# Attention with experts: half of the rotary projections replaced by row swaps through DMA

## The chip, the cores and the metric

The kernel runs on the 8 cores of one Trainium2 chip. The metric is the device time in microseconds of the slowest core. Each core has TensorE (PE; its weight loads are shown as PEld), VectorE (DVE), ScalarE (ACT), GpSimd (POOL) and SyncE (SP), which here only issues DMAs.

## The reference

The input is x, 2 x 1024 tokens of 128 features in float32. xn is its layer norm. The output is x plus two terms computed from xn.

```python
q = xn @ wq.T                      # 16 heads of 64
latent = xn @ w_kv_down.T          # 64 wide
k, v = latent @ w_k_up.T, latent @ w_v_up.T
q = q * cos + rotate_half(q) * sin # the same for k
probs = softmax(q @ k.T / 8 + causal)
attention = (probs @ v) merged over heads @ wo.T
combine = routing weights: sigmoid gates, 2 of 4 groups, 4 of 16 experts
experts = sum_e combine[e] * (silu(xn @ expert_up[e]) @ expert_down[e])
shared = silu(xn @ shared_up) @ shared_down
out = x + attention + experts + shared
```

`rotate_half` swaps the two halves of a head's 64 values and changes the sign of one.

## The kernel before, in words

Each core takes one of the two sequences and every fourth query row of it (256 rows), and all 1024 keys. The rows are 8 chunks of 32. Heads are taken in four quads of four, n = 0 to 3. A step u handles one quad and two chunks, a short and a long one, whose causal lengths add up to 9 blocks of 128 keys; there are four steps to a quad and U = 16 in all. For chunk pairs the order is (3,4), (2,5), (1,6), (0,7) in even quads and the reverse in odd ones.

The loop counter is k, from -1. Each engine has its own loop over k with a fixed order by hand. In iteration k TensorE does `scores(k + 1)` (L430), `project(k - 4)` (L463, values times output weights, by head), `fill(k, 0)`, `weigh(k - 3)` (L453, probabilities times latents) and `fill(k, 1)`. VectorE does `row_max(k + 1, 0)` (L785), `fill(k, 0)`, `turn_probs(k)` (L794, a transpose by 32 x 32 blocks; called turn k below), `fill(k, 1)` and `row_max(k + 1, 1)`. ACT does the exponentials (L606) and copies and scales PSUM (L549). Scores of step u wait for the maxima of step u - 2 and, in part, u - 1 (`max_done`), for the quad's queries and their swapped copy (`in_q`), and for both pairs of keys (`keys_pool`).

`fill` is where other work is laid in, by step and slot (0 or 1):

- Rotary queries and keys of quads 1 to 3. The weights come in two orders, as they are and with the two halves swapped, so TensorE makes both q and its swapped form, and no row has to move. A quad is five pieces: z = 0 the queries (`project_queries`, L319), z = 1 to 4 the keys (`project_keys`, L329: pair 0 plain and swapped, pair 1 plain and swapped). Each piece uses the same two PSUM banks 6 and 7 and is followed by one VectorE product with the cosines or sines (L744, L768) before TensorE may write the next. `pieces_at` puts them at steps -1, 0, 1 for quad 1, at 3, 4, 5 for quad 2 and at 7, 8, 9 for quad 3.
- POOL adds cosine and sine products: `combine` (L927) gives the queries, `make_keys` (L941) the keys of a pair, in iterations in which the piece's number is 0, 2 or 4.
- SP then swaps the upper and the lower 64 rows of the queries (`swap_queries`, L270, two DMAs).
- The routing runs in small operations that pass between VectorE (`route_scores` to `route_inverse`, in iterations -1 to 4) and POOL (`route_groups` to `route_weights`, iterations 0 to 4, behind that iteration's rotary sum). POOL also casts `sel` in iteration 3 (L1023), ahead of `route_chosen`.
- At (5, 1) TensorE transposes the routing weights (L506) and waits for `comb_done`. In step 6 it spreads them over the hidden columns (`spread`, L476), and VectorE multiplies (`gate`, L860): gate 0 at (6,0), gates 1 and 2 at (6,1), gate 3 at (7,0). Quad 3's first piece waits for all four gates, since they use the same banks.
- `expert_down` (L488) in ten parts, two in each of iterations 10 to 14.

SP issues in order. In step u the four DMAs of `exchange(u)` (L280, `turned` to `probT`, 144 KB each) wait for turn u and, from u = 4, for an earlier `weigh`. `swap_queries(n)` stands ahead of `exchange` of step 4(n - 1). The loads of all weights and tables are issued at the start.

POOL's order in iteration k: rotary sums, the cast (k = 3), the routing stage, and `add_rows(k - 4)` (L1005) from k = 8 on. ACT's `scale_rows(u)` waits for `added` of an earlier step from u = 6 on.

## Time and profile before

| | |
|---|---|
| median of 3 runs | 126.16 us (125.79 to 126.63) |
| profiled execution | 127.39 us |
| its span on the slowest core (core 4) | 125.3 us |
| spans of the cores | 120.3 to 125.3 us |
| mean granted TensorE clock by core | 0.944 (core 4) to 1.000 (core 6) |
| DMA traffic of core 4 | 17.99 MB, mean 144 GB/s |

The span runs from the first to the last instruction of the core; the execution has some 2.1 us around it. Rows of the trace give a start, a length and what an engine waited for before. PE rows of one group overlap, as matmuls are pipelined; a group's length runs from its first start to its last end. The engines' busy times lie beside each other and don't add up to the span.

### The profile page before, as it was taken

Reading aid. Unit: us, or ns where it says so; the run is one execution under the profiler, and the core shown is the slowest. Engines: PE = TensorE matmul, PEld = TensorE weight load, DVE = VectorE, ACT = ScalarE, POOL = GpSimd, SP = SyncE. Lnnn points to the kernel's source line nnn. Section 1 sums busy time; section 2 is a strip of 40 time slices with the busy share of each in tenths; the row PEclk is TensorE's granted clock in tenths of the full one; section 3 lists DMA queues with packets and bytes.
Section 4 is the critical chain, followed back from the end, with each engine's and each line's share of the span. In section 5 each row is a group of like instructions: output and inputs, shape, how many; then the busy total and the mean of one; then the engine's idle time right before and its main releaser. Section 6 shows DMA issues by size and latency. Waiting matters only on the chain.

```text
span 125.3 us, 3491 instructions; the slowest of 8 cores (120.3 to 125.3 us)
## 1 busy us (share of the span) xinstructions
PE 108.0 (86%) x1386; PEld 68.2 (54%) x1386; DVE 83.5 (67%) x197; ACT 53.9 (43%) x142; POOL 39.1 (31%) x54
## 2 busy tenths in 40 slices
PE   6939989986999919999986689999999999949991
PEld 5717745564545406645444464545757757739660
DVE  0298625735799887899998839998566477750001
ACT  3116273262143613626458151715625735841550
POOL 5000348400418251484770004184702201220220
PEclk9995999989999995999999999999899999985999
DMA  1999999990122544738436720855555645738301
GB/s 28 269 299 300 305 275 248 288 322 39 40 49 50 138 84 109 187 63 219 106 87 143 168 66 6 188 138 144 124 132 128 159 92 131 181 82 214 94 5 42
DMA packets 13888, 17.99 MB, mean 144 GB/s; under 512 B 1968, under 2 KB 10800, under 8 KB 13872
## 3 DMA queue, kind: packets, MB, share of 16 engines
q1 hardware_dynamic: 13440, 17.40, 53.4%
q10 hardware_dynamic: 432, 0.37, 1.1%
q8 instruction: 11, 0.18, 0.6%
q14 instruction: 5, 0.04, 0.1%
HBM read 7.14 MB, written 0.13 MB: 58 GB/s over the span
## 4 chain that ended last, share of the span: by engine, by line
PE 58%; DVE 20%; issue 10%; ACT 6%; DMA 4%; DVEq 0%
PE ps L430 12%; PE ps L453 10%; PE ps L329 9%; PE ps L319 8%; PE ps L463 7%; DVE prod_k L768 5%; DVE turned L794 5%; PE ps L356 4%; DMA xin<-xq 4%; PE ps L488 3%; DVE prod L744 3%; ACT scaled L549 2%; DVE prob L785 2%; ACT prob L606 2%; PE ps L303 1%
## 5 line engine op out<-in xcount | busy, mean ns | idle before, releaser
L606 ACT ACTIVATE prob<-prob,negmax 128x512 f32<-128x512 f32 (+7 forms) x32 | 24.5, 770 | 9.0 <-DVE negmax L785 9.0
L794 DVE STREAM_TRANSPOSE turned<-prob 128x1152 f32<-128x1152 f32 x16 | 22.0, 1374 | 8.6 <-ACT prob L606 8.5
L785 DVE CUSTOM_DVE_ANT_0 prob<-ps,mask 128x512 f32<-128x512 f32 (+7 forms) x32 | 23.6, 742 | 2.6 <-PE ps L430 2.5
L430 PE MATMUL ps<-kx,qx 64*32 64x384 f32 (+3 forms) x256 | 22.0, 455 | 2.9 <-DVE negmax L785 2.6
L453 PE MATMUL ps<-probT,lat 128*64 128x128 f32 x288 | 22.3, 295 | 2.0 <-ACT scaled L549 1.6
L453 PEld LDWEIGHTS ps<-probT,lat 128*64 128x64 f32 x288 | 18.8, 146 | 7.6 <-issue 7.6
L329 PE MATMUL ps<-latT,wk_sb 64*64 64x512 f32 (+1 forms) x160 | 17.6, 525 | 2.3 <-DVE prod L744 1.3
L941 POOL TENSOR_TENSOR kx<-prod_k 128x1024 f32<-128x1024 f32 x6 | 14.2, 2372 | 15.6 <-DVE prod_k L768 15.6
L430 PE MATMUL ps<-kx,qx_swap 64*32 64x256 f32 (+3 forms) x224 | 18.2, 429 | 0.0
L768 DVE TENSOR_TENSOR prod_k<-ps,rope_k 128x1024 f32<-128x1024 f32 x12 | 14.7, 1225 | 1.9 <-PE ps L329 1.9
L1005 POOL TENSOR_TENSOR acc<-acc,scaled 128x256 f32<-128x256 f32 x10 | 7.3, 731 | 24.8 <-ACT scaled L549 24.8
L549 ACT ACTIVATE scaled<-ps,rden 128x128 f32<-128x128 f32 x24 | 7.4, 364 | 17.6 <-PE ps L463 17.6
L430 PEld LDWEIGHTS ps<-kx,qx 64*32 64x32 f32 x256 | 8.0, 109 | 12.3 <-issue 10.6
L927 POOL TENSOR_TENSOR qx<-prod 128x512 f32<-128x512 f32 x4 | 5.1, 1272 | 25.7 <-DVE prod L744 25.7
L319 PE MATMUL ps<-xT,wq_sb 128*128 128x256 f32 x32 | 10.7, 493 | 1.4 <-issue 1.0
L463 PE MATMUL ps<-mix,oT 128*32 128x128 f32 (+1 forms) x256 | 11.2, 281 | 0.7 <-ACT oT L549 0.7
L319 PEld LDWEIGHTS ps<-xT,wq_sb 128*128 128x128 f32 x32 | 7.7, 253 | 4.1 <-issue 2.1
L549 ACT ACTIVATE oT<-ps 128x256 f32<-128x256 f32 (+2 forms) x20 | 6.2, 332 | 7.8 <-PE ps L453 7.8
L463 PEld LDWEIGHTS ps<-mix,oT 128*32 128x32 f32 (+1 forms) x256 | 6.1, 109 | 5.3 <-issue 3.8
L754 DVE TENSOR_TENSOR prod_k<-ps,rope_k 128x512 f32<-128x512 f32 x8 | 5.2, 686 | 5.7 <-PE ps L329 5.7
L329 PEld LDWEIGHTS ps<-latT,wk_sb 64*64 64x64 f32 x160 | 4.5, 131 | 7.3 <-DVE prod L744 2.4
L909 DVE TENSOR_TENSOR final<-xin,ps 128x256 f32<-128x256 f32 x1 | 0.4, 422 | 11.1 <-PE ps L518 11.1
(103 smaller groups left out, 122.0 us busy)
## 6 DMA issues: line engine op xcount, KB each, us to landing
probT<-turned SPq DMA_DIRECT2D x64, 144.0 KB, 2.8
rope_k<-c_rope_k SPq DMA_DIRECT2D x4, 256.0 KB, 9.3
qx_swap<-qx SPq DMA_DIRECT2D x8, 128.0 KB, 2.9
up<-e_up SPq DMA_DIRECT2D x1, 640.0 KB, 8.1
down<-e_down SPq DMA_DIRECT2D x1, 640.0 KB, 10.3
wq_sb<-wq SPq DMA_DIRECT2D x2, 256.0 KB, 7.2
wk_sb<-wk SPq DMA_DIRECT2D x2, 256.0 KB, 8.1
wv_sb<-wv SPq DMA_DIRECT2D x2, 256.0 KB, 5.8
```

Source lines behind the costliest of these rows:

```text
L319: last = nc.tensor.matmul(ps[:, PIECE_BANK + pair, t * NQ:(t + 1) * NQ], wq_sb[:, n, pair, t, :], xT[:, 0:NQ], start=True, stop=True)
L329: last = nc.tensor.matmul(ps[to:to + HD, bank + g, 0:tokens.stop - tokens.start], wk_sb[rows, 4 * n + 2 * pair + i, t, :], latT[rows, tokens],
L430: last = nc.tensor.matmul(places[CHUNK * h:CHUNK * (h + 1), at:at + width], (qx, qx_swap)[g][n % 2][row:row + HD, h // 2, c * CHUNK:(c + 1 ...
L453: last = nc.tensor.matmul(ps[half, out_bank(u), r * P:(r + 1) * P], lat[:, TOKEN_BLOCKS.index(kb), :], probT[s][:, :, place(u, r, kb), :], ...
L463: last = nc.tensor.matmul(ps[CHUNK * h:CHUNK * (h + 1), out_bank(u), (2 + r) * D:(3 + r) * D], oT[u % 2][rows, r, CHUNK * h:CHUNK * (h + 1 ...
L549: return nc.scalar.activation(dst, src, ACT.Copy, scale=scale)
L606: nc.scalar.activation(score_sb(u, r), score_sb(u, r), ACT.Exp, bias=negmax[:, col:col + 1], scale=-1.0, accum_out=den[:, col:col + 1]).th ...
L768: nc.vector.tensor_tensor(prod_k[pair][:, t].rearrange("p g (h n) -> p g h n", h=2), ps[:, PIECE_BANK:PIECE_BANK + 2, :].rearrange("p g (h ...
L785: nc.vector.tensor_tensor_reduce(score_sb(u, r), score_ps(u, r), score_mask(u, r), -HD ** -0.5, 3e38, ALU.add, ALU.min, accum_out=negmax[: ...
L794: nc.vector.transpose(turned[u % SLOTS][:].rearrange("p b i n -> p i b n"), prob[u % 2][:].rearrange("p (i b n) -> p i b n", i=BLOCKS, b=4 ...
L941: nc.gpsimd.tensor_tensor(kx[n % 2][:, pair], prod_k[pair][:, 0], prod_k[pair][:, 1], ALU.add).then_inc(keys_pool, 1)
L1005: nc.gpsimd.tensor_tensor(chunk_pair(u), chunk_pair(u), scaled[u % 2][:], ALU.add).then_inc(added, 1)
```

## The change

- For quads 1 to 3 only the plain weights are projected: one matmul per pair for the queries instead of two, two key pieces instead of four. The weights of the swapped order are kept for quad 0 alone.
- VectorE makes the same five products per quad from them. The product with the sines is made in unswapped rows (`z % 2`: the sine product of a pair comes first now), and the two key products of a pair read the same PSUM.
- The sine product changes rows by DMA: the queries in `q_turned`, the keys in `k_turned`, in two DMAs each, from odd to even partitions and back (the two halves of a head lie on alternate partitions). SP issues them: in step 2u = slot_of(n) `turn_queries` and `turn_keys` of pair 0, behind `exchange(u)`; a step later `swap_queries` and `turn_keys` of pair 1, again behind the exchange.
- POOL's `combine` and `make_keys` also wait for these DMAs (`in_q_turned`, `in_k_turned`).
- The sines change sign in the table, and quad 0 subtracts where it added.
- Places, counted as 2u + slot: products of quad 1 at -2 to 2 and of quad 2 at 6 to 10 as before; of quad 3 at 16 to 20, one step later (steps 8, 9, 10). Projections stand at 0, 1 and 3 behind a quad's first place.
- `spread` 0 and 1 at (6, 0), 2 and 3 at (7, 0); gates 0 and 1 at (6, 1), 2 and 3 at (7, 1).
- `expert_down` from (10, 1) to (15, 0), one part to a slot.

```diff
+def products_before(n, z):
     return (FIRST_PIECES + (n - 1) * PIECES if n else 0) + z
-def pieces_at(u, slot):
-
-    n, at = (u + 1) // PER_QUAD + 1, 2 * ((u + 1) % PER_QUAD) + slot
-    if n >= QUADS or u < -1 or at >= PIECES:
-        return []
-    return [(n, at)]
+def projections_before(n, z):
+
+    return (FIRST_PIECES + (n - 1) * 3 if n else 0) + z
+def slot_of(n):
+
+    return (0, -2, 6, 16)[n]
+def products_at(u, slot):
+
+    return [(n, z) for n in range(1, QUADS) for z in range(PIECES) if slot_of(n) + (0, 1, 2, 3, 4)[z] == 2 * u + slot]
+def projections_at(u, slot):
+
+    return [(n, z) for n in range(1, QUADS) for z in range(3) if slot_of(n) + (0, 1, 3)[z] == 2 * u + slot]
...
+            def turn_queries(n):
+
+                sp.wait_ge(rope_dve, products_before(n, 1))
+                for i in range(2):
+                    sp.dma_start(q_turned[bass.ds(i, HD, step=2)],
+                                 prod[bass.ds(1 - i, HD, step=2), :, 1, :]).then_inc(in_q_turned, 16)
+            def turn_keys(n, pair):
+
+                sp.wait_ge(rope_dve, products_before(n, 2 * pair + 2))
+                if n >= 2:
+                    sp.wait_ge(keys_pool, keys_made(n - 1, pair))
+                for i in range(2):
+                    sp.dma_start(k_turned[pair][bass.ds(i, HD, step=2)],
+                                 prod_k[pair][bass.ds(1 - i, HD, step=2), 1]).then_inc(in_k_turned[pair], 16)
...
-            for u in range(U):
-                for n in queries_swapped_before(u):
-                    swap_queries(n)
-                exchange(u)
+            for u in range(-1, U):
+                if u >= 0:
+                    exchange(u)
+                for n in range(1, QUADS):
+                    at = 2 * u - slot_of(n)
+                    if at == 0:
+                        turn_queries(n)
+                        turn_keys(n, 0)
+                    elif at == 2:
+                        swap_queries(n)
+                        turn_keys(n, 1)
...
             def project_piece(n, z):
-                pe.wait_ge(rope_dve, pieces_before(n, z))
-                if (n, z) == (QUADS - 1, 0):
-                    pe.wait_ge(gated, ECH // 2)
                 if z == 0:
+                    pe.wait_ge(rope_dve, products_before(n, 0))
+                    if n == QUADS - 1:
+                        pe.wait_ge(gated, ECH // 2)
                     project_queries(n)
                 else:
-                    project_keys(n, (z - 1) // 2, (z - 1) % 2, PIECE_BANK, slice(0, KHALF))
+                    pe.wait_ge(rope_dve, products_before(n, 2 * z - 1))
+                    project_keys(n, z - 1, 0, PIECE_BANK, slice(0, KHALF))
...
-                if u == SPREAD_AT:
-                    spread(2 * slot)
-                    spread(2 * slot + 1)
-                if U - 6 <= u <= U - 2:
-                    expert_down(2 * (u - U + 6) + slot)
+                if slot == 0 and u in (SPREAD_AT, SPREAD_AT + 1):
+                    spread(2 * (u - SPREAD_AT))
+                    spread(2 * (u - SPREAD_AT) + 1)
+                if (U - 6, 1) <= (u, slot) <= (U - 1, 0):
+                    expert_down(2 * (u - U + 6) + slot - 1)
...
-                dve.wait_ge(rope_pe, pieces_before(n, z) + 1)
-                pair, t = (z - 1) // 2, (z - 1) % 2
+                pair, t = (z - 1) // 2, z % 2
+                dve.wait_ge(rope_pe, projections_before(n, pair + 2))
...
-                if (u, slot) == (SPREAD_AT, 0):
-                    gate(0)
-                if (u, slot) == (SPREAD_AT, 1):
-                    gate(1)
-                    gate(2)
+                if slot == 1 and u in (SPREAD_AT, SPREAD_AT + 1):
+                    gate(2 * (u - SPREAD_AT))
+                    gate(2 * (u - SPREAD_AT) + 1)
...
+                pool.wait_ge(in_q_turned, STACK * n)
                 if n >= 2:
                     pool.wait_ge(scores_done, PER_QUAD * (n - 1))
-                nc.gpsimd.tensor_tensor(qx[n % 2][:], prod[:, :, 0, :], prod[:, :, 1, :], ALU.add).then_inc(rot_done, 1)
+                nc.gpsimd.tensor_tensor(qx[n % 2][:], prod[:, :, 0, :], q_turned[:], ALU.add).then_inc(rot_done, 1)
...
-                pool.wait_ge(rope_dve, pieces_before(n, 2 * pair + 3))
+                pool.wait_ge(rope_dve, products_before(n, 2 * pair + 3))
+                pool.wait_ge(in_k_turned[pair], STACK * n)
                 if n >= 2:
                     pool.wait_ge(scores_done, PER_QUAD * (n - 1))
-                nc.gpsimd.tensor_tensor(kx[n % 2][:, pair], prod_k[pair][:, 0], prod_k[pair][:, 1],
+                nc.gpsimd.tensor_tensor(kx[n % 2][:, pair], prod_k[pair][:, 0], k_turned[pair][:],
                                         ALU.add).then_inc(keys_pool, 1)
```

## Rows read from the trace of the kernel before

**Rows 1.** Busy time of TensorE over the whole span (the page's first part)
```profile
PE 108.0 (86%) x1386; PEld 68.2 (54%) x1386; DVE 83.5 (67%) x197; ACT 53.9 (43%) x142; POOL 39.1 (31%) x54
```

**Rows 2.** Windows by step: stretch, length, busy us of each engine (instructions), PEclk, DMA share, GB/s
```profile
33.55:39.32 5.77, 5.51 (x65) 2.83 (x64) 5.67 (x15) 2.71 (x6) 2.08 (x1) 1.00 0.21 48
...
69.72:76.84 7.12, 6.08 (x83) 3.88 (x83) 4.65 (x9) 2.56 (x8) 0.99 (x1) 1.00 0.36 83
...
95.94:100.50 4.56, 4.36 (x75) 3.20 (x74) 2.91 (x7) 2.51 (x7) 0.74 (x1) 1.00 0.62 145
```

**Rows 3.** Timeline of TensorE: start us, us, engine, line, operation, count, [idle before <-releaser]
```profile
46.55 0.59 PE L430 MATMUL ps<-kx,qx 64*32 64x512 f32 x1 [2.59 <-DVE negmax L785]
...
63.66 0.28 PE L506 MATMUL ps<-identb,comb 128*128 128x128 bf16 x2 [0.52 <-DVE prod_k L768]
...
72.54 1.97 PE L319 MATMUL ps<-xT,wq_sb 128*128 128x256 f32 x8 [0.96 <-issue]
...
81.07 1.09 PE L329 MATMUL ps<-latT,wk_sb 64*64 64x512 f32 x8
```

**Rows 4.** Timeline of VectorE, the same columns
```profile
37.08 1.37 DVE L794 STREAM_TRANSPOSE turned<-prob 128x1152 f32<-128x1152 f32 x1
...
48.91 0.21 DVE L837 MAX8 top<-route 128x8 f32<-128x16 f32 x2
...
52.59 1.37 DVE L794 STREAM_TRANSPOSE turned<-prob 128x1152 f32<-128x1152 f32 x1
...
60.29 0.18 DVE L853 TENSOR_REDUCE route<-route 128x2 f32<-128x32 f32 x1
...
68.69 1.25 DVE L860 TENSOR_TENSOR hid<-hid,ps 128x512 f32<-128x512 f32 x2
...
74.54 1.23 DVE L744 TENSOR_TENSOR prod<-ps,rope_q 128x1024 f32<-128x1024 f32 x1 [2.10 <-PE ps L319]
...
75.68 1.37 DVE L794 STREAM_TRANSPOSE turned<-prob 128x1152 f32<-128x1152 f32 x1
...
86.19 1.37 DVE L794 STREAM_TRANSPOSE turned<-prob 128x1152 f32<-128x1152 f32 x1
```

**Rows 5.** Groups by line: names, shapes, count, busy us, mean ns, idle before <-releasers
```profile
L606 ACT ACTIVATE prob<-prob,negmax 128x512 f32<-128x512 f32 (+7 forms) x32 | 24.5, 770 | 9.0 <-DVE negmax L785 9.0
...
L941 POOL TENSOR_TENSOR kx<-prod_k 128x1024 f32<-128x1024 f32 x6 | 14.2, 2372 | 15.6 <-DVE prod_k L768 15.6
```

**Rows 6.** Timeline of SP's queue: DMAs issued one behind the other
```profile
53.99 2.48 SPq L280 DMA_DIRECT2D probT<-turned  x4
...
79.85 1.19 SPq L270 DMA_DIRECT2D qx_swap<-qx  x2
```

**Rows 7.** DMA issues: engine, count, KB each, median us from issue to landing
```profile
probT<-turned SPq DMA_DIRECT2D x64, 144.0 KB, 2.8
```

**Rows 8.** Windows of 1 us around a swap, an exchange and a wait of TensorE
```profile
34.00:35.00 1.00, 1.00 (x36) 0.41 (x24) 0.90 (x6) 0.25 (x1) 0.00 (x0) 1.00 0.85 197
...
41.40:42.40 1.00, 1.00 (x11) 0.83 (x8) 0.69 (x1) 0.34 (x2) 0.00 (x0) 1.00 0.90 219
...
47.20:48.20 1.00, 1.00 (x21) 0.33 (x5) 0.60 (x1) 0.76 (x4) 0.00 (x0) 0.50 0.88 218
```

**Rows 9.** Timeline of POOL, the same columns as rows 3
```profile
52.76 1.28 POOL L927 TENSOR_TENSOR qx<-prod 128x512 f32<-128x512 f32 x1 [1.34 <-DVE prod L744]
...
53.98 1.04 POOL L1023 CAST sel<-sel_raw 128x1024 bf16<-128x1024 f32 x1
...
60.95 0.24 POOL L988 TENSOR_TENSOR route<-route 128x32 f32<-128x32 f32 x1 [0.55 <-DVE route L855]
...
62.84 0.21 POOL L995 CAST comb<-route 128x32 bf16<-128x32 f32 x1
```

**Rows 10.** Chain of waits in order of time: start us, us, engine and line
```profile
46.55 1.98 PE ps L430 x24
...
91.45 1.23 PE ps L430 x24
```

More of the change, by code:

```diff
@@ L159, in block_kernel @@
         prod_k = [sb(f"prod_k{s}", [P, 2, 2, KHALF]) for s in range(2)]
+        q_turned = sb("q_turned", [P, 2, NQ])
+        k_turned = [sb(f"k_turned{s}", [P, 2, KHALF]) for s in range(2)]
         kx = [sb(f"kx{s}", [P, 2, 2, KHALF]) for s in range(2)]
@@ L217, in block_kernel @@
         in_q = [sem(f"in_q{s}") for s in range(2)]
+        in_q_turned = sem("in_q_turned")
+        in_k_turned = [sem(f"in_k_turned{s}") for s in range(2)]
         in_prob = [sem(f"in_prob{s}") for s in range(SLOTS)]
@@ L317, in project_queries @@
                 for pair in range(2):
-                    for t in range(2):
-                        last = nc.tensor.matmul(ps[:, PIECE_BANK + pair, t * NQ:(t + 1) * NQ], wq_sb[:, n, pair, t, :],
+                    for t in range(1 if n else 2):
+                        weights = wq_sb[:, n - 1, pair, :] if n else wq_first[:, pair, t, :]
+                        last = nc.tensor.matmul(ps[:, PIECE_BANK + pair, t * NQ:(t + 1) * NQ], weights,
                                                 xT[:, 0:NQ], start=True, stop=True)
@@ L328, in project_keys @@
                         rows, to = slice(HD * g, HD * (g + 1)), HD * (i ^ g)
+                        if n:
+                            weights = wk_sb[rows, 4 * (n - 1) + 2 * pair + i, :]
+                        else:
+                            weights = wk_first[rows, 2 * pair + i, t, :]
                         last = nc.tensor.matmul(ps[to:to + HD, bank + g, 0:tokens.stop - tokens.start],
-                                                wk_sb[rows, 4 * n + 2 * pair + i, t, :], latT[rows, tokens],
+                                                weights, latT[rows, tokens],
                                                 start=True, stop=True, tile_position=(HD * g, to))
@@ L491, in fill @@
             def fill(u, slot):
-                for n, z in pieces_at(u, slot):
+                for n, z in projections_at(u, slot):
                     project_piece(n, z)
@@ L776, in add_keys @@
                 nc.vector.tensor_tensor(kx[0][:, 1, :, NQ:], prod_k[1][:, 0, :, NQ:], prod_k[1][:, 1, :, NQ:],
-                                        ALU.add).then_inc(keys_dve, 1)
+                                        ALU.subtract).then_inc(keys_dve, 1)
             def row_max(u, r):
@@ L862, in fill @@
             def fill(u, slot):
-                if (u, slot) == (SPREAD_AT + 1, 0):
-                    gate(3)
-                for n, z in pieces_at(u, slot):
+                for n, z in products_at(u, slot):
                     turn_piece(n, z)
@@ L1015, in _ @@
             for k in range(-1, U + LAG + 1):
-                for n, z in pieces_at(k, 0) + pieces_at(k, 1):
+                for n, z in products_at(k, 0) + products_at(k, 1):
                     if z == 0:
@@ L1081 @@
         cos, sin = np.cos(angle).astype(np.float32), np.sin(angle).astype(np.float32)
-        turns = np.stack([np.stack([cos, cos], 1), np.stack([-sin, sin], 1)], 2)
+        turns = np.stack([np.stack([cos, cos], 1), np.stack([sin, -sin], 1)], 2)
         seen = np.arange(P)[None, :] <= SHARE * (np.arange(P) % CHUNK)[:, None] + j
```

48 lines of the change are left out of this document (27 added, 21 removed).

## The prediction

> **What bounds the kernel now.** I read first the busy times and the windows by step [rows 1, 2]. TensorE is busy for 86% of the span, but the load is not even: while the keys of quad 1 are made (scores 1 to scores 2, 33.55 to 39.32 us; quads and steps are counted from 0), VectorE has 5.67 us of work in 5.77; from scores 12 on a step takes 4.56 us and VectorE is busy for half of it. So the middle of the kernel, where the change removes matmuls, is VectorE's, and only the last quad is TensorE's. Scores 4 waited 2.59 us for a row maximum, not for TensorE's own queue [rows 3]. One step is out of line: scores 8 to scores 9 takes 7.12 us with VectorE busy for 4.65 [rows 2], since the last gate lets quad 3's query projection begin, the product waits 2.10 us for it, and the turn of step 7 waits behind the product [rows 3, 4].
>
> **What is removed.** Each of quads 1 to 3 loses half of its query piece of 8 records, 1.97 us, and two of its four key pieces of 8 records, 1.09 us each with an overlap of 0.05 [rows 3]: 1.0 + 2 x 1.05 = 3.1 us of TensorE, 9.3 in all. VectorE still makes five products of 1.2 us per quad [rows 4], and POOL the same sums. In a stretch bound by VectorE the 9.3 us are worth only the idle time that they caused before a product. For quad 1 that is the query product 1.0 us earlier, and some 0.5 us more at the second pair of keys, so VectorE is about 1.5 us ahead after step 1. The weight loads shrink from 256 to 128 KB for each half quad; they land long before they are used, and I count 0 (at most 0.2 us gained, none lost).
>
> **What is added.** Six transfers of 512 KB (two DMAs each) for keys and three of 256 KB for queries, all issued by SP. SP runs in order, and in step u the four DMAs of exchange(u) stand ahead, which wait for the turn of step u. Behind them go in one step the two query DMAs and two key DMAs, in the next the swap's two and two key DMAs. An exchange is issued in 2.5 to 2.6 us, a swap's pair in 1.2 [rows 6]; a DMA lands 2.8 us after its issue [rows 7]. The trace has no transfer between alternate partitions, and none inside the chip of 256 KB; the nearest stretches, a swap's and an exchange's, move 197 to 219 GB/s at 0.85 to 0.90 busy, so 230 to 240 GB/s when full [rows 8]. Counted from the end T of the turn: with the last issue at T + 4.4 and a landing 3.0 later the floor for second-pair keys is T + 7.4. By volume, exchange 590 + swap 262 + keys 524 kB is 1376 kB, at 240 GB/s 5.7 us; the fixed part of a DMA is 2.8 - 147 kB / 219 GB/s = 2.1 us; together T + 7.8, and T + 8.4 at 219 GB/s. I take T + 7.9. A penalty for alternate partitions could make it T + 10. Queries behind an exchange land at T + 2.6 + 0.6 + 2.8 = T + 6.0.
>
> In sentences apart: the Trainium skill (DMA: Bandwidth & Descriptors, Anatomy of one DMA) says that a semaphore wait happens on the issuing sequencer and not in the DMA engines. That speaks against this change, as a turned row that is ready can't pass an exchange that isn't. The same section fits a DMA as about 2.0 us plus bytes at 436 GB/s; by it 1376 kB would take 3.2 us, the landing would be bound by issue and come about 0.9 us earlier than by the rows.
>
> **Step by step.** (a) Quad 1, keys of pair 1. T0 moves from 38.4 [rows 4] to 37.4; T0 + 7.9 = 45.3, with the pair's product and its own waits 45.7. POOL's sum takes 2.37 us [rows 5], so scores 4 begins at 48.1 instead of 46.55. POOL's route_mask stands behind the sum, and VectorE's route_best behind that: 48.5 against 48.91 [rows 4]. The 1.5 us gained are gone; the next query product comes at about 51.75 against 51.45, and T3 is 54.2 (53.9 before).
>
> (b) Quad 2, queries. They land at 54.2 + 6.0 = 60.2. POOL then does combine 1.28, the cast 1.04, and route_chosen, three small ones, 0.95 [rows 9]: 63.5. VectorE's route_inverse, at 60.29 before, waits until then: +3.3 us on the engine that bounds the stage. POOL goes on with the keys' sum, 2.4 (66.0), and route_weights, 60.95 to 63.05 before, so 2.1 (68.1). TensorE's transposes of the combine weights wait there, in front of scores 7: 63.66 becomes 68.1, +4.4 [rows 3]. The maxima of score 7, ACT's scaling behind project(2) and the exponentials follow, so the turn of step 6 ends at 73.0 to 73.9, the later with TensorE at its lower clock after so long an idle; before it ended at 68.7, where the gates begin [rows 4].
>
> (c) Step 7. Quad 3's projection leaves it, and gates fall in pairs behind the turns. Before, from turn 6 to turn 7 it took 77.0 - 68.7 = 8.3 us. After: two gates 1.3, the maximum of 640 columns 0.75, the exponential behind it 0.8 to 1.0 [rows 5], the turn 1.3: 4.3. Turn 7 ends at 77.3 to 78.2. This is the change's gain, 4 us, and it repays (b) almost wholly.
>
> (d) Steps 8 and 9 carry products 0 to 3 of quad 3 between them, with all of VectorE's maxima, turns and two gates; adding them gives 10.0 us, so T9 is 87.3 to 88.2. Before it was 86.19 + 1.37 = 87.5, with all five products done.
>
> (e) Quad 3, keys of pair 1: the last needed. They land at T9 + 7.9, POOL's sum takes 2.4: T9 + 10.3 = 97.6 to 98.5, middle 98.0. Before, scores 12 began at 91.4 [rows 10], 3.9 us after the turn. VectorE's work of that interval, with two products moved into it, is only about 6 us, so it cannot hide the transfer. This term is +6.6 and stands at the head of a quad that runs at TensorE's pace: nothing behind it has slack, as steps 12 to 15 repeat 4.56 us.
>
> (f) After a wait of 2.6 us TensorE ran at 0.50 of its clock (1.2 GHz) in the trace [rows 3, 8]: scores 4 took 1.98 us, 0.75 more than scores 12, which are of the same widths [rows 10]. Here it waits over 4 us. I add 0.75, between 0 and twice that, if what stands behind the scores runs slow too, as the profile before has a slow stretch of its own just there. (g) Expert products one slot later: the first was ahead of the wait and is in its shadow, the last goes into step 15, where TensorE waited for ACT over a microsecond; 0, at most 0.7 either way.
>
> **Sum.** The profiled span is 125.3 us and the execution 127.39; the median of the runs is 126.16, less by 1.2. (e) and (f) give +7.35, counted from scores 12 on with the rest of the span (33.9 us) unchanged. 126.16 + 7.35 = 133.5 us.
>
> **Rivals.** First, only the last transfer is late. If POOL's queue order costs nothing in (b), turn 6 ends as before, turn 7 at 73.4, T9 at 83.4, scores 12 at 93.7: 2.3 + 0.75 later, 129.2 us. For it: POOL is seldom busy [rows 5, 9] and needs only the landing to come 3 us sooner; against it, the cast and route_chosen stand behind the wait by the code's order. 17%. Second, faster. The mechanism is step 7: its 4.0 us stay, if the turned rows arrive inside existing slack; 126.16 - 4.0 = 122.2. It decides by whether POOL can begin the last keys' sum by 91.4 - 2.4 = 89.0, which is T9 + 1.6 at the earliest T9, shorter than one landing; it would need SP to send them ahead of exchange(9), which it does not. 7%. Third, the alternate partitions are slow (nothing in the trace prices them): landings at T + 10 shift (a), (b) and (e) by 2 each, of which step 7 hides one; 133.5 + 4 = 137.5. 12%. Fourth, the gains and losses cancel: the halved matmuls change nothing where VectorE bounds, and an earlier T9 with landings by issue leaves scores 12 within a microsecond; 126.2. 6%. My forecast has 58%.
>
> **How the numbers follow.** A measurement of this kernel tells about 1% from no change. Only the second rival is faster, only the fourth is the same: 7% and 6%, and slower has 58 + 17 + 12 = 87%. The range runs from just under the first rival, 128.5, to just over the third, 138.0; it leaves out the two cases without a loss and the far ends of the others, some 18%.
>
> **What would show it.** Right: TensorE's wait ahead of the first scores of the last quad, 4 us or more, released by POOL's key sum, which itself waits for a DMA; VectorE's wait before route_inverse of 2 to 4 us; no stretch near 7 us at scores 8; the query and key matmuls of the quads behind the first halved in count. Wrong: SP finding its waits already met and the last keys landing less than 5 us after turn 9; POOL free at route_chosen; or a span in which scores 12 starts by 92 us.

## The result, and the profile after

The changed kernel takes 139.47 us (median of 4 runs, 138.53 to 140.56) against 126.38 (125.79 to 126.63) for the kernel before on the same chip: ratio 1.1049, 95% interval 1.0909 to 1.1189. It is slower, as forecast, but by 13.1 us and not by 7.35, and the time lies above the range of 128.5 to 138.0. The profiled execution took 138.53 us with a span of 136.4 us on core 0 (133.9 to 136.4 over the cores); the mean clock of the cores is 0.872 to 0.922, before it was 0.944 to 1.000. Some executions are in a slower state, in which the cores of one die show a lower clock: medians here are over all executions, ratios are over the others alone, and the traces of `poolfirst`, `reordered`, `nohold`, `filledgap` and `twice` are of slow ones.

The page's first part for core 0, the row of the granted clock, two groups of instructions by line with their idle time, and the DMA issues:

```profile
PE 104.5 (77%) x1326; PEld 65.9 (48%) x1326; DVE 86.3 (63%) x197; ACT 53.9 (40%) x142; POOL 38.8 (28%) x54
...
PEclk9995599999995555999955999999995999999999
...
L989 POOL TENSOR_TENSOR kx<-prod_k,k_turned 128x1024 f32<-128x1024 f32 x6 | 14.1, 2352 | 10.9 <-DMA k_turned<-prod_k 8.4
L974 POOL TENSOR_TENSOR qx<-prod,q_turned 128x512 f32<-128x512 f32 x3 | 3.8, 1272 | 36.1 <-DMA q_turned<-prod 36.1
...
probT<-turned SPq DMA_DIRECT2D x64, 144.0 KB, 2.8
k_turned<-prod_k SPq DMA_DIRECT2D x12, 256.0 KB, 2.6
q_turned<-prod SPq DMA_DIRECT2D x6, 128.0 KB, 2.4
```

TensorE has 60 records fewer than in [rows 1], but only 3.5 us less busy time, since many of them ran at half the clock. The transfers themselves are no slower than others: 2.4 and 2.6 us from issue to landing, beside 2.8 in [rows 7]. The time lies in front of them, in SP's queue. The three waits that the prediction named are all there. SP's queue, POOL and TensorE of core 0 around scores 12 (turn 9 ends at 92.06):

```profile
92.47 2.55 SPq L312 DMA_DIRECT2D probT<-turned  x4
95.12 1.19 SPq L284 DMA_DIRECT2D qx_swap<-qx  x2
96.41 1.20 SPq L302 DMA_DIRECT2D k_turned<-prod_k  x2
```
```profile
99.82 2.34 POOL L989 TENSOR_TENSOR kx<-prod_k,k_turned 128x1024 f32<-128x1024 f32 x1 [1.94 <-issue]
```
```profile
102.26 1.03 PE L475 MATMUL ps<-kx,qx 64*32 64x512 f32 x1 [4.59 <-issue]
```

The last two rows say `issue`, which names no releaser. By the times it is the transfer and the sum: the last of SP's DMAs goes out at 97.0 and lands 2.6 us later by the median, at 99.6, and the sum ends at 102.16, 0.1 us ahead of the scores. The last keys' sum begins 7.8 us behind the turn (predicted 7.9), and scores 12 10.2 us behind it (predicted 10.3). For quad 2, POOL and VectorE of core 0 (turn 3 ends at 57.3):

```profile
63.09 1.27 POOL L974 TENSOR_TENSOR qx<-prod,q_turned 128x512 f32<-128x512 f32 x1 [8.81 <-DMA q_turned<-prod]
64.31 1.04 POOL L1071 CAST sel<-sel_raw 128x1024 bf16<-128x1024 f32 x1
...
66.17 2.34 POOL L989 TENSOR_TENSOR kx<-prod_k,k_turned 128x1024 f32<-128x1024 f32 x1
...
70.71 0.21 POOL L1043 CAST comb<-route 128x32 bf16<-128x32 f32 x1
```
```profile
35.64 1.28 DVE L863 TENSOR_TENSOR route<-route 128x8 f32<-128x8 f32 x1
...
66.25 0.19 DVE L899 TENSOR_REDUCE route<-route 128x2 f32<-128x32 f32 x1 [2.60 <-POOL route L1031]
66.47 2.06 DVE L900 TENSOR_SCALAR route<-route 128x2 f32<-128x2 f32 x1
68.57 0.17 DVE L901 RECIPROCAL route<-route 128x2 f32<-128x2 f32 x1
...
76.62 1.38 DVE L840 STREAM_TRANSPOSE turned<-prob 128x1152 f32<-128x1152 f32 x1 [1.58 <-ACT prob L651]
...
80.91 1.38 DVE L840 STREAM_TRANSPOSE turned<-prob 128x1152 f32<-128x1152 f32 x1 [0.32 <-ACT prob L651]
```

The queries land 5.7 us behind the turn (predicted 6.0) and route_inverse waits 2.60 us for POOL. Turn 6 to turn 7 takes 4.3 us, from end to end, as predicted. Two rows are not as predicted: operations on 8 and 2 elements per partition take 1.28 and 2.06 us instead of 0.17, and each ends with a POOL sum that runs beside it.

To compare kernels without the start of each run I took from every core's trace the ends of the turns (T0 to T9), the start of scores 12 (S12) and the end, in us after the first scores, and the median of the eight cores:

| kernel | T0 | T2 | T5 | T6 | T7 | T9 | S12 | end | S12 to end |
|---|---|---|---|---|---|---|---|---|---|
| before | 11.5 | 22.1 | 37.8 | 41.6 | 49.9 | 60.4 | 63.6 | 96.1 | 32.5 |
| after | 11.7 | 24.0 | 44.7 | 50.3 | 54.6 | 64.4 | 75.5 | 109.7 | 34.1 |
| places | 11.5 | 22.1 | 38.0 | 41.9 | 46.1 | 57.2 | 63.7 | 96.1 | 32.4 |
| notransfer | 10.6 | 20.5 | 36.2 | 40.0 | 44.3 | 54.1 | 61.3 | 95.0 | 33.8 |
| poolfirst | 11.8 | 23.1 | 39.7 | 43.9 | 49.1 | 58.9 | 70.1 | 104.3 | 34.3 |
| ahead | 11.8 | 24.5 | 40.7 | 44.7 | 49.0 | 58.8 | 65.8 | 99.3 | 33.0 |
| reordered | 11.7 | 22.8 | 39.1 | 43.0 | 47.3 | 57.0 | 64.0 | 96.8 | 33.0 |
| nohold | 10.6 | 19.7 | 42.9 | 48.5 | 52.8 | 62.5 | 74.2 | 109.0 | 34.7 |
| reordnohold | 10.6 | 19.7 | 37.1 | 41.0 | 45.3 | 55.0 | 61.9 | 96.3 | 34.2 |
| filled | 10.6 | 19.7 | 36.5 | 40.4 | 44.7 | 54.4 | 61.9 | 94.7 | 32.9 |
| filledgap | 10.6 | 19.7 | 37.0 | 40.9 | 45.2 | 54.9 | 61.8 | 92.7 | 30.8 |

After against before: T9 +4.0, the way from T9 to S12 11.1 for 3.2 (+7.9), the rest +1.6, and the first scores 0.6 earlier, 12.9 us in all. The cores' median span grew by 12.2 us.

### The profile page after: what moved, and what is told of

It is laid out like the page before. It is cut to its first block, busy times and chain, and to the rows that moved or that the text cites. A ratio compares the mean times of both kernels' runs of the same rounds, so it can differ in the third digit from the quotient of the medians.

```text
span 136.4 us, 3389 instructions; the slowest of 8 cores (133.9 to 136.4 us)
## 1 busy us (share of the span) xinstructions
PE 104.5 (77%) x1326; PEld 65.9 (48%) x1326; DVE 86.3 (63%) x197; ACT 53.9 (40%) x142; POOL 38.8 (28%) x54
## 4 chain that ended last, share of the span: by engine, by line
PE 33%; DVE 18%; SPq 14%; DMA 13%; issue 11%; ACT 5%; POOL 4%; DVEq 0%; POOLq 0%
SPq L312 10%; PE ps L475 9%; PE ps L359 5%; DMA xin<-xq 4%; DVE turned L840 4%; PE ps L401 4%; PE ps L498 4%; PE ps L373 4%; PE ps L508 3%; DVE prob L831 3%; DVE prod_k L814 3%; DMA probT<-turned 2%; DMA k_turned<-prod_k 2%; DMA qx_swap<-qx 2%; ACT scaled L594 2%
## 5 line engine op out<-in xcount | busy, mean ns | idle before, releaser
L475 PE MATMUL ps<-kx,qx 64*32 64x384 f32 (+3 forms) x256 | 26.2, 529 | 6.7 <-issue 4.6
L651 ACT ACTIVATE prob<-prob,negmax 128x512 f32<-128x512 f32 (+7 forms) x32 | 24.5, 770 | 13.9 <-DVE negmax L831 13.9
L498 PE MATMUL ps<-probT,lat 128*64 128x128 f32 x288 | 20.4, 277 | 6.2 <-ACT scaled L594 3.8
L475 PE MATMUL ps<-kx,qx_swap 64*32 64x256 f32 (+3 forms) x224 | 21.7, 498 | 0.0
L498 PEld LDWEIGHTS ps<-probT,lat 128*64 128x64 f32 x288 | 17.1, 136 | 9.6 <-issue 9.0
L989 POOL TENSOR_TENSOR kx<-prod_k,k_turned 128x1024 f32<-128x1024 f32 x6 | 14.1, 2352 | 10.9 <-DMA k_turned<-prod_k 8.4
L974 POOL TENSOR_TENSOR qx<-prod,q_turned 128x512 f32<-128x512 f32 x3 | 3.8, 1272 | 36.1 <-DMA q_turned<-prod 36.1
L1053 POOL TENSOR_TENSOR acc<-acc,scaled 128x256 f32<-128x256 f32 x10 | 7.3, 734 | 22.8 <-ACT scaled L594 22.8
L508 PE MATMUL ps<-mix,oT 128*32 128x128 f32 (+1 forms) x256 | 11.5, 290 | 0.7 <-ACT oT L594 0.7
L373 PE MATMUL ps<-latT,wk_sb 64*64 64x512 f32 x48 | 6.6, 618 | 4.0 <-DVE prod_k L814 2.5
L475 PEld LDWEIGHTS ps<-kx,qx_swap 64*32 64x32 f32 x224 | 6.8, 116 | 1.8 <-issue 1.4
L533 PE MATMUL ps<-down,hid 128*128 128x128 f32 x40 | 7.1, 300 | 0.0
L429 PE MATMUL ps<-prob 128*128 128x256 f32 x14 | 5.8, 601 | 1.2 <-DVE prob L743 1.2
```

The lines of the kernel that those rows point to most:

```text
L373: last = nc.tensor.matmul(ps[to:to + HD, bank + g, 0:tokens.stop - tokens.start], weights, latT[rows, tokens], start=True, stop=True, tile ...
L475: last = nc.tensor.matmul(places[CHUNK * h:CHUNK * (h + 1), at:at + width], (qx, qx_swap)[g][n % 2][row:row + HD, h // 2, c * CHUNK:(c + 1 ...
L498: last = nc.tensor.matmul(ps[half, out_bank(u), r * P:(r + 1) * P], lat[:, TOKEN_BLOCKS.index(kb), :], probT[s][:, :, place(u, r, kb), :], ...
L508: last = nc.tensor.matmul(ps[CHUNK * h:CHUNK * (h + 1), out_bank(u), (2 + r) * D:(3 + r) * D], oT[u % 2][rows, r, CHUNK * h:CHUNK * (h + 1 ...
L651: nc.scalar.activation(score_sb(u, r), score_sb(u, r), ACT.Exp, bias=negmax[:, col:col + 1], scale=-1.0, accum_out=den[:, col:col + 1]).th ...
L989: nc.gpsimd.tensor_tensor(kx[n % 2][:, pair], prod_k[pair][:, 0], k_turned[pair][:], ALU.add).then_inc(keys_pool, 1)
```

## The experiments

**The parts of the change, one at a time.** `places` is the kernel before with the new places alone (quad 3's five pieces at 16 to 20, spread and gates in steps 6 and 7, expert parts from (10, 1)). `oldplaces` is the changed kernel with the old ones. `notransfer` leaves out the row change of quads 1 to 3: POOL adds the sine products as they stand, so those rotary values are other ones.

```diff
 places, on the kernel before:
-    n, at = (u + 1) // PER_QUAD + 1, 2 * ((u + 1) % PER_QUAD) + slot
+    return [(n, z) for n in range(1, QUADS) for z in range(PIECES) if (0, -2, 6, 16)[n] + z == 2 * u + slot]
 oldplaces, on the changed kernel:
-    return (0, -2, 6, 16)[n]
+    return (0, -2, 6, 14)[n]
 notransfer, on the changed kernel:
-                        turn_queries(n)
-                        turn_keys(n, 0)
...
-                nc.gpsimd.tensor_tensor(qx[n % 2][:], prod[:, :, 0, :], q_turned[:], ALU.add).then_inc(rot_done, 1)
+                nc.gpsimd.tensor_tensor(qx[n % 2][:], prod[:, :, 0, :], prod[:, :, 1, :], ALU.add).then_inc(rot_done, 1)
```

> The kernel before with the new places alone: quad 3's five pieces a step later, gates and spreads in pairs at steps 6 and 7, expert products from (10, 1); both weight orders are projected and nothing is turned by DMA. My theory: step 7 shrinks from 8.3 to about 4.5 us, and most of it is given back ahead of scores 12, as the last product now ends some 3.7 us behind turn 9 and POOL's sum takes 2.4 more; 125.5 us, between 124 and 127. Rival (the later places cost most of the loss by themselves): 130 us or more.

Measured 125.91 us, ratio 0.9983 (0.9934 to 1.0032). Step 7's gain is there (T7 46.1 for 49.9) and is lost again ahead of S12, as the last key sum moves with the places.

> The changed kernel with quad 3, the gates, the spreads and the expert products in the places of before; only the halved projections and the turned transfers remain. My theory: the wait ahead of scores 12 (about 7 us) goes, as the last keys are sent a step earlier, but the 4 us gained in step 7 go too, and the loss of about 10 us by turn 6 stays: 137 us, between 134 and 139. Rival (the wait ahead of scores 12 is most of the loss and nothing else grows): 132 us. Rival (no place matters): 139.5 us.

Measured 136.8 us, 1.0795 (1.07 to 1.0889). The places as such are not what costs; under the transfers the new ones are even the worse.

> The changed kernel without the nine turned transfers; POOL adds the sine products in their own rows. It leaves out the change of rows for quads 1 to 3, so that its rotary sums are others. My theory: the waits behind the transfers are the loss, so the time falls below that of before, to 124 us (122 to 126.5), and TensorE's mean clock rises to 0.95 or more. Rival (fewer matmuls lower TensorE's clock by themselves): the clock stays near 0.90 and the time at 130 us or more.

Measured 125.7 us, 0.9945 (0.9891 to 0.9998). So the whole loss comes with the transfers and the waits on them, and without them the halved projections gain little: S12 is 2.3 us earlier, but the end 1.1.

**The removed matmuls put back.** `twice` issues each projection matmul of quads 1 to 3 of the changed kernel two times, so TensorE has its old load with the new waits.

```diff
-                        last = nc.tensor.matmul(ps[:, PIECE_BANK + pair, t * NQ:(t + 1) * NQ], weights,
-                                                xT[:, 0:NQ], start=True, stop=True)
+                        for again in range(2 if n else 1):
+                            last = nc.tensor.matmul(ps[:, PIECE_BANK + pair, t * NQ:(t + 1) * NQ], weights,
+                                                    xT[:, 0:NQ], start=True, stop=True)
```

> The changed kernel with each projection matmul of quads 1 to 3 issued twice (the second writes the same values), so that TensorE has the work of before again and the transfers stay. If fewer matmuls are why TensorE's clock is down at scores 2, scores 2 take 1.3 us again, about 3 us come back there, the clock rises by 0.02 or more and the time is 136.5 us. If the clock falls by the waits behind the transfers alone, the time is 139 to 141 us and scores 7 and 12 are slow as before.

Measured 145.24 us, 1.1429 (1.1305 to 1.1553). The low stretch behind turn 0 went, as the idea of too little work has it, but the trace gives another reason. In `twice` POOL's combine doesn't meet VectorE's small operations (see the held operations below), and TensorE waits 1.23 us there instead of 2.2 to 2.3, the same as in `nohold`, which has no added matmuls. Scores 7 and 12 stay slow with the doubled matmuls, and these cost 5.8 us. So nothing here shows that more work would bring the clock back.

**The two queue orders.** `ahead` lets SP issue the turned transfers ahead of the step's exchange, `poolfirst` lets POOL do the cast and the routing stage ahead of its rotary sums, `reordered` has both; `aheadlast` is `ahead` for quad 3 alone.

```diff
 ahead, in SP:
-                if u >= 0:
-                    exchange(u)
                 for n in range(1, QUADS):
...
+                if u >= 0:
+                    exchange(u)
 poolfirst, in POOL, ahead of combine and make_keys:
+                for at, stage in enumerate((route_groups, route_mask, route_count, route_chosen, route_weights)):
+                    if k == ROUTE_AT + 1 + at:
+                        stage()
```

> The changed kernel with SP's order turned round: in each step the turned transfers go ahead of the exchange (and turned keys of pair 1 ahead of the swap). My theory (SP's order makes the landings late): queries land some 4.5 us earlier, so VectorE no longer waits for POOL at route_inverse (3.2 us), and the last keys land about 4.7 us behind turn 9 instead of 7.8, so the wait ahead of scores 12 shrinks by 3; with some of the low clock gone, 131 us (129 to 134). Rival (the volume of the transfers sets the landing, not the order): 138 us or more.

> The changed kernel with POOL's routing stage (and the cast) ahead of its rotary sums in each iteration; SP as changed. My theory: VectorE's wait at route_inverse (3.2 us) and the 2.1 us that its small addition is held by POOL's key sum go, but the wait ahead of scores 12 hangs on turn 9 and stays; 134.5 us (132.5 to 136.5). Rival (the wait at route_inverse has slack behind it, as step 7 repays it): 138 us or more.

> Both orders changed: SP's turned transfers ahead of the exchange and POOL's routing ahead of the rotary sums. My theory: little beyond the first alone by turn 6, since either takes the wait at route_inverse away; 130 us (128 to 132). Rival (they add up, as each is worth its 4 to 5 us by itself): 126 us or less.

> The changed kernel in which SP issues the turned transfers of quad 3 alone (steps 8 and 9) ahead of exchange(8) and exchange(9); quads 1 and 2 stay behind the exchange. This prices the last wait by itself. My theory: the time from turn 9 to scores 12 falls from 10.2-11.8 us to the 7 of the kernel with all transfers ahead, scores 8 to 9 are unchanged (turn 6 stays at about 50.3 us after the first scores, late by 8.7), so about 4 us less: 135.5 us (134 to 137). Rival (the wait at scores 12 is only the shadow of the delay of the middle, or the exchange, now later, holds TensorE instead): within 1 us of 139.5.

The first three ran on a chip on which the kernel before took 128.88 us (127.01 to 130.63). `ahead` took 129.78 us (no interval can be given), `poolfirst` 136.39, 1.0693 (1.0523 to 1.0862), `reordered` 129.95, 1.0228 (0.9937 to 1.0519), and on another chip `aheadlast` 136.04, 1.0732 (1.0689 to 1.0774). T9 to S12 falls from 10.2 to 11.8 us to 6.8 to 7.1 in the three kernels with SP's order mended (`aheadlast`, S12 at 71.3, among them), and POOL's order alone brings T6 from 50.3 to 43.9. The two orders are the causes of the two large waits: shown.

**The held operations.** `noadd` leaves out the 1e-20 that is added to the sum of the chosen gates, the operation that took 2.06 us. `nohold` keeps everything, but POOL's combine of quad 1 waits until VectorE is through with route_pairs, so that the two don't overlap; `reordnohold` is the same on `reordered`.

```diff
 noadd, route_inverse:
-                then(nc.vector.tensor_scalar(r_[6][:, QT:2 * QT], r_[6][:, 0:QT], 1e-20, None, ALU.add))
 nohold, combine (pairs_done is dve_own's value behind route_pairs):
                 pool.wait_ge(in_q_turned, STACK * n)
+                if n == 1:
+                    pool.wait_ge(dve_own, pairs_done[0])
```

> The changed kernel without the addition of 1e-20 ahead of the reciprocal of the four weights' sum, which leaves out that addition. In the trace this small operation of VectorE takes 2.06 us, until POOL's key sum ends. If the kind of operation is held (an operation of this kind inside SBUF while POOL works), 2 us go and the time is 137.5 us; if POOL holds whatever VectorE does next there, the reciprocal takes the wait over and the time stays at 139.5 us.

Measured 140.26 us, 1.0973 (1.0811 to 1.1134): a miss. T5 came 1.6 us earlier, T6 only 0.5. The reciprocal took 0.17 us beside POOL's sum and did not take the wait over, so it is the kind of operation that is held. But POOL's key sum ran at the same time and route_weights stands behind it, so the hold of 2 us at route_inverse lay beside POOL's own work and cost almost nothing.

> The changed kernel, in which POOL's combine of quad 1 also waits until VectorE is through with route_pairs, so that the two never run beside each other. In the changed kernel one of the small operations of route_pairs takes 1.1 to 1.3 us instead of 0.17, and ends with that combine. My theory: this hold is what turned the predicted turn 0 of 10.6 us after the first scores into 11.7; without it turn 0 comes at 10.6 to 10.9, and scores 4 (22.2 us) and turn 3 (29.2 us) some 0.8 to 1.1 us earlier, the whole 138.5 us (137.5 to 139.3). Rival (turn 0 waits for something else, for instance the exponential behind scores 0 or a slower TensorE): turn 0 stays at 11.7, turn 3 at 29.2.

> The same wait in the kernel with both orders mended (turned transfers ahead of the exchange, POOL's routing ahead of its rotary sums), whose scores 12 began at 64.0 us after the first scores, against 63.6 before. My theory: turn 0 at 10.6 to 10.9 instead of 11.7, each later turn 0.6 to 1.1 earlier, scores 12 at 63.0 to 63.4; with the clock of the kernel with both orders mended a ratio of 1.005 to 1.02 (1.023 without this wait). Rival (the slack taken away at turn 0 is given back at the next transfer, as the landing sets the keys): scores 4 and scores 12 unchanged, ratio 1.02 to 1.03.

`nohold`: 139.26 us, 1.0968 (1.0877 to 1.1058). `reordnohold`: 126.7 us, 0.998 (0.9927 to 1.0032), better than expected. T0 came at 10.6, the value predicted, and T2 not 1.1 but 4.3 us earlier. VectorE of `nohold`, core 0:

```profile
31.52 0.17 DVE L863 TENSOR_TENSOR route<-route 128x8 f32<-128x8 f32 x1
```

TensorE of core 3 in the changed kernel and in `nohold`, the key projection that waits for VectorE's product. The first scores are at 24.4 us in the one and at 27.8 in the other, so 3.5 us are to be added to compare them:

```profile
34.74 1.98 PE L373 MATMUL ps<-latT,wk_sb 64*64 64x512 f32 x8 [2.19 <-DVE prod_k L814]
```
```profile
37.24 1.09 PE L373 MATMUL ps<-latT,wk_sb 64*64 64x512 f32 x8 [1.22 <-DVE prod_k L814]
```

Windows of the same two cores over the same stretch of work (columns as in rows 2), the changed kernel first:

```profile
33.00:34.50 1.50, 0.00 (x0) 0.00 (x0) 1.50 (x5) 1.39 (x4) 0.00 (x0) 1.00 0.42 167
34.50:38.00 3.50, 3.26 (x14) 1.66 (x15) 2.68 (x4) 0.61 (x3) 2.35 (x1) 0.53 0.16 32
38.00:41.50 3.50, 3.50 (x38) 2.04 (x37) 1.53 (x9) 1.51 (x3) 0.50 (x2) 0.50 0.93 252
```
```profile
36.50:38.00 1.50, 0.76 (x8) 0.21 (x8) 1.50 (x2) 1.11 (x4) 0.74 (x1) 1.00 0.00 0
38.00:41.50 3.50, 3.50 (x52) 2.61 (x48) 3.50 (x10) 1.37 (x2) 2.12 (x3) 1.00 0.37 83
41.50:45.00 3.50, 1.46 (x27) 0.51 (x25) 3.47 (x8) 1.37 (x6) 0.00 (x0) 1.00 0.92 249
```

In the changed kernel TensorE waited 2.19 us and then ran at the lower of its two levels, 1.2 GHz; without the hold it waits 1.22 us and keeps 2.4 GHz. It is so on all eight cores (2.2 to 2.3 us with the lower clock behind it, 1.2 us without). So an operation on 8 elements, held for 1.1 us, cost 4.3 us at turn 2. In `nohold` the wait for quad 1's keys then swallows most of it: T9 is 1.9 us earlier, the end 0.7, and the time of 139.26 can't be told from that of the changed kernel. With the queue orders mended 2.0 us of it reach turn 9 and S12 by the traces.

**Quad 3 elsewhere.** `early` is `reordered` with quad 3 a slot earlier and the gates ahead of the products. `tight` is `places`, `tightturn` `reordered`, with quad 3's products at 16, 17, 17, 18, 19, the last sine transfer ahead of exchange(9).

```diff
 early:
-    return (0, -2, 6, 16)[n]
+    return (0, -2, 6, 15)[n]
 tight, on places:
-    return [(n, z) for n in range(1, QUADS) for z in range(PIECES) if (0, -2, 6, 16)[n] + z == 2 * u + slot]
+    return [(n, z) for n in range(1, QUADS) for z in range(PIECES) if (range(5), range(-2, 3), range(6, 11), (16,17,17,18,19))[n][z] == 2 * u + slot]
```

> The changed kernel with both orders mended (turned transfers ahead of the exchange, POOL's routing ahead of its rotary sums), quad 3's products one slot earlier (places 15 to 19 instead of 16 to 20, and the DMAs with them), and the gates ahead of the products of their slot. It asks whether the halved projections can beat the kernel before once their keys are there in time. My theory: with both orders mended scores 12 began 0.4 us late of the kernel before (64.0 against 63.6 us after the first scores); a slot earlier brings the last keys by 1 to 2 us, so scores 12 at 62 to 63 and, at the clock of the kernel before, 125 to 127 us on this chip's scale of 126.2, a ratio of 0.99 to 1.01. Rival (what the transfers cost is the clock: TensorE waits where its matmuls were removed and gets the lower clock after it): scores 12 on time and yet 128 to 131 us, ratio 1.015 to 1.035, with low-clock stretches in most cores behind scores 2 to 8.

> The kernel before (all five pieces projected, no transfers) with the changed kernel's places, but quad 3's pieces at 16, 17, 17, 18, 19 instead of 16 to 20, so that the last key product follows turn 9 at once. With the new places alone turn 9 came 3.2 us earlier than before (57.2 against 60.4 us after the first scores), but the last key sum began 4.0 us behind it instead of 1.2 us ahead of it. Here turn 9 carries one product more and an idle time for the second projection of its slot, 2.3 us together (59.5), the sum begins 1.3 us behind it and scores 12 at 62 to 63.3, against 63.6 before: 124.8 to 126.2 us on a scale of 126.2, ratio 0.990 to 1.000. Rival (the gain of step 7 can't be kept, since the last product comes where the key projections allow it): scores 12 at 63.6 or later, ratio 1.00 to 1.01.

> The changed kernel with both orders mended and quad 3's products at 16, 17, 17, 18, 19: the last sine product stands ahead of turn 9 and its transfer ahead of exchange(9), so the last keys land about when the cosine product is done. Turn 9 comes at 58.2 to 59 us after the first scores (57.0 with the orders mended alone, plus a product and some wait for TensorE), the sum 1.5 to 2.5 behind it, scores 12 at 62.5 to 63.5. If this hidden transfer is all that the halved projections lacked: ratio 0.99 to 1.005. Rival (it also pays with TensorE's clock, as the kernel with quad 3 a slot earlier did): scores 12 on time but the rest of the span 0.5 to 1.5 us longer and a mean clock of 0.94 to 0.96, ratio 1.005 to 1.025.

`early`: 129.23 us, 1.0203 (1.016 to 1.0247), `tight` 126.36, 0.9999 (0.9959 to 1.0039), `tightturn` 132.12, 1.0353 (1.0243 to 1.0462). Both hopes fell. In `early` the query product waits for TensorE behind the gates again and turn 9 is at 61.1; in `tight` S12 is at 63.6, with turn 9 at 59.2. In `tightturn` S12 is not on time either (67.5): POOL's add_rows stands behind the key sum of pair 0, ACT's scaling waits for add_rows, and TensorE's weigh, ahead of scores 12, waits for ACT (core 3):

```profile
89.79 2.37 PE L501 MATMUL ps<-probT,lat 128*64 128x128 f32 x18 [5.09 <-ACT scaled L597]
```

**The wait at scores 12 filled.** Expert parts 0 to 4 at (10, 1), ahead of scores 12, the others one to a step. `filledafter` does so in the changed kernel, `filled` in `reordnohold`, `filledbefore` in the kernel before as a control; `filledgap` is `filled` with the later parts at slot 0.

```diff
-                if (U - 6, 1) <= (u, slot) <= (U - 1, 0):
-                    expert_down(2 * (u - U + 6) + slot - 1)
+                for part in range(10):
+                    if (u, slot) == ((U - 6, 1) if part < 5 else (U - 10 + part, 1) if part < 9 else (U - 1, 0)):
+                        expert_down(part)
 filledgap:
+                    if (u, slot) == ((U - 6, 1) if part < 5 else (U - 10 + part, 0)):
```

> The changed kernel with expert parts 0 to 4 all at (10, 1), ahead of scores 12, and the rest one to a step from (11, 1) to (14, 1) and (15, 0). It tests my term (f): that TensorE's wait at scores 12 is paid twice, as time and as lower clock behind it (from scores 12 to the end 34.1 us against 32.5 before). The changed kernel's TensorE has over 5 us of idle time there; four more parts fill 2.6 us of it (more at the lower clock) and take 0.64 us from each of four later steps. My theory: scores 12 unmoved (75.5 us after the first scores), the rest 31 to 32 us, so 136.5 us (135.5 to 137.5), ratio 1.08. Rival (the clock behind the wait isn't set by it, and the last steps are bound by something else than TensorE): within 1 us of 139.5.

> The same places for the expert parts in the kernel with both orders mended and POOL's combine of quad 1 behind route_pairs; that kernel had scores 12 at 61.9 us after the first scores (63.6 before) but took 34.2 us from there (32.4 before), so its time was that of the kernel before. TensorE waited 2.3 us at scores 12; four more parts fill it. My theory: scores 12 at 61.9 to 62.3, the rest 30.5 to 32.5, 122.5 to 125 us, ratio 0.97 to 0.99: the first version that beats both kernels. Rival (the low clock stretches come from elsewhere): the rest stays at 34, ratio 0.995 to 1.01.

> Control: the same places for the expert parts in the kernel before, where TensorE doesn't wait at scores 12. The four parts moved ahead push scores 12 back by 1.9 us (three of them, as the fourth stood there) and the steps behind are as much shorter: 126.2 us, ratio 0.995 to 1.005. If it too gets faster by 1% or more, the gain of the filled kernels is that of the expert parts and not of the wait they fill.

`filledafter` took 141.28 us, 1.123 (1.1136 to 1.1323), a miss: TensorE still waits 2.7 us (core 1) and still runs low behind it on seven of the eight cores. `filled` took 124.77, 0.9903 (0.9856 to 0.9949), faster than both kernels: from scores 12 to scores 13 it took 4.56 us instead of the 5.94 of `reordnohold`, since the clock now stays up on all cores; the one core of `reordnohold` on which it stayed up took 4.56 us too. `filledbefore` took 127.73, 1.0125 (1.0048 to 1.0203), so the gain is not that of the parts' places; its S12 moved 1.6 us back and nothing came back later. That refutes a part of my premise: with one part less a step still took 4.56 us. TensorE of `filled`, core 2:

```profile
98.77 0.64 PE L508 MATMUL ps<-mix,oT 128*32 128x128 f32 x16
100.25 1.28 PE L498 MATMUL ps<-probT,lat 128*64 128x128 f32 x18 [0.84 <-ACT scaled L595]
101.46 0.71 PE L533 MATMUL ps<-down,hid 128*128 128x128 f32 x4
```

The part that I had taken out (slot 0) lay in the gap in which TensorE waits for ACT; the other (slot 1) is on the chain scores 1.23, project 0.62, scaling 0.77, weigh 1.28, part 0.64 (with gaps 4.56).

> The filled kernel with the four later parts at slot 0 instead of slot 1: parts 0 to 4 at (10, 1), then one part at (11, 0) to (15, 0). In the filled kernel each of the last steps still took 4.56 us, though it had one part less: the chain of a step is scores 1.23, project 0.62, ACT's scaling 0.77, weigh 1.28 and the part of slot 1, 0.64 us; the part of slot 0, which I had taken out, lay in the 0.84 us that TensorE waits for ACT. With the part in that gap and none behind weigh my theory gives 3.92 us a step: four steps, 2.6 us less than the filled kernel, 121.5 to 123 us, ratio 0.965 to 0.975. Rival (the steps are held at 4.5 us by something else, such as ACT, VectorE's maxima or the lower clock, which comes where TensorE has less to do): ratio 0.98 to 1.00.

```profile
95.09 0.65 PE L508 MATMUL ps<-mix,oT 128*32 128x128 f32 x16
95.66 0.71 PE L533 MATMUL ps<-down,hid 128*128 128x128 f32 x4
96.57 1.28 PE L498 MATMUL ps<-probT,lat 128*64 128x128 f32 x18 [0.20 <-ACT scaled L595]
```

A step now takes 3.92 us, exactly as expected, S12 to the end 30.8, and the whole 123.68 us (122.34 to 124.62), ratio 0.9818 (0.9728 to 0.9907): less than hoped for (0.965 to 0.975), as three steps became shorter and not four, but the best median of the series. No run puts these places into the kernel before, whose steps behind scores 12 took the same 4.56 us, so how much of the 1.8% comes with the halved projections and how much with the places is open.

## Why the prediction was wrong in its size

The direction held, and SP's order, POOL's order and step 7 did what was forecast. What failed is that two prices stood at nothing, the hold of VectorE's small operations in (a) and TensorE's lower clock in (a) and (b), and that (e) and (f) were too small. By its own steps:

(a) Missed, and the first in order. The landing behind the turn was right (7.6 us, against 7.9), but T0 was forecast 1.0 us earlier and came 0.1 later. POOL's combine, whose time is now set by a landing, held an operation of route_pairs; edits on VectorE's small operations were counted at nothing. Nor did the delay of scores 4 (measured 2.6, forecast 1.55) melt: turn 3 was 2.3 us late, forecast 0.3. `nohold` shows the hold's part: 1.9 us of the 4.0 at turn 9. The 7.9 itself was reckoned from the bytes, with the last issue at 4.4; on core 0 that issue came at 4.9 behind turn 9, and with the DMA engines 0.83 to 0.99 busy from turn 9 to 99.0 us no run tells whether issue or bytes set it.

(b) The chain was right: combine 5.8 us behind turn 3, route_weights done 13.6 behind it (forecast 13.9). Missed is what follows. From there to turn 6 core 0 took 7.1 us, forecast 4.9 to 5.8: TensorE had waited 5.24 us and ran scores 7 at 0.50 of its clock, in 2.31 us instead of 1.23. That this explains the excess is worked out from the rows; no run shows it alone. Together with (a), turn 6 was 8.7 us late, forecast 4.3 to 5.2.

(c) and (d) Right in length: T6 to T7 4.3 us, T6 to T9 14.1, forecast 14.3. Turn 9 was 4.0 us late all the same, from (a) and (b).

(e) Right in kind, a little small: 10.2 to 11.8 us on the cores for a forecast 10.3; but I had set it against 3.9 us on one core, and the median of the cores before is 3.1, so the term is 7.4 to 7.9 and not 6.6. `aheadlast` gives 4.2 us of S12 back.

(f) Mis-sized: the rest grew by 1.6 us, forecast 0.75, and the same lower clock struck in two or three earlier stretches of each core that the sum had at nothing. I had seen this price beside scores 4 [rows 3, 8] and applied it to one wait instead of to each. `filled` shows the link at scores 12.

(g) The new places of the parts cost nothing to speak of (`places`), but the premise behind (e), that the last quad runs at TensorE's pace without slack, was too coarse: it is a chain with a gap of 0.84 us.

So of the missing 5.7 us 4.0 are at turn 9 (the hold 1.9, the rest argued as lower clock), 1.3 in (e) and 0.85 in (f), less the 0.6 us by which the first scores came earlier, together 5.5. The rival of slow alternate partitions (137.5) came nearest in time and is refuted by its own rows: 2.6 us from issue to landing for 256 KB. The first rival's sum has a slip: by the 4.3 us of (c) its turn 7 is at 73.0 and not 73.4, its time 128.8.

The Trainium skill (DMA: Bandwidth & Descriptors, Anatomy of one DMA) gives 2.0 us plus bytes at 436 GB/s, a fit of DMAs that GpSimd issues, while these are SP's. An estimate from it is 2.6 us for 256 KB and 2.3 for 128, and the trace has 2.6 and 2.4. The landing was nevertheless not the 0.9 us earlier that I derived from it, as SP's eight issues took until 97.61, 5.5 us behind the turn.

## What to carry to other kernels

A wait that is added to an in-order queue also moves everything that the queued work runs beside: before trading matmuls for transfers, list what each engine does in the new overlap, small operations too. Price the lower clock at every wait of TensorE that becomes longer, not at the largest alone, and look whether work that is due later can fill it. Before calling a stretch bound by an engine, follow one step's chain: 4 matmuls moved from behind weigh into a gap of 0.84 us took 0.64 us from each step, while 4 taken out of the gap took nothing.

## What was not expected of the hardware

A POOL sum of two SBUF operands holds some of VectorE's small operations until it ends: 128x8 with two inputs took 1.28 us, 128x2 with one and a constant 2.06, both 0.17 elsewhere, while a reduction beside the same sum took 0.19, and in `noadd` the reciprocal beside it 0.17. On core 6 of the changed kernel the 128x2 operation began at 63.61 us, the sum at 63.64, and it took 0.17. Over a core this was 2.65 to 4.65 us in the changed kernel and about 1 us before. The Trainium skill (SBUF — State Buffer, SBUF: two separate sides) says that the port pair which GpSimd and VectorE share is an exclusive lock, kept for the whole instruction by whichever starts first, against VectorE operations with two SBUF inputs or in a two-port mode. The trace agrees for the operation with two inputs and on who starts first; in which mode the 128x2 one ran, no run here shows.

TensorE's clock fell to 1.2 GHz after a wait of 2.19 us (core 3, up to 34.74) and stayed there to 41.5 us. Each of the eight cores of the changed kernel waits 2.2 to 2.3 us at this place and has such a stretch that begins 9.8 to 11.7 us after its first scores. In `nohold`, `twice` and `notransfer` the wait is 1.2 us, and the first low stretch begins no earlier than 16.9. A wait of one length is not always paid: the 2.59 us ahead of scores 4 in the kernel before fell on all eight cores, the lower clock behind it on three. What decides is not settled by these runs: filling 2.6 us of a longer wait kept the clock up on one core of eight in `filledafter`, filling one of 2.3 us on all eight in `filled`.
